# Two edge-gather layers replaced by a dense weighted adjacency, built once in DRAM and multiplied in split float32r

**Profile.** One profiled execution on the slowest core, in us unless ns is written; L12 is line 12 of the kernel. 1 busy time (PEld: TensorE's weight loads), 2 busy tenths in 40 slices (PEclk: granted clock), 3 DMA queues, 4 the chain that ended last, 5 costly groups with the idle time before them and its releaser, 6 DMA issues. The chain is left out here.

```text
span 5465.7 us, 82576 instructions
## 1 busy us (share of the span) xinstructions
PE 4126.8 (76%) x20406; PEld 3748.4 (69%) x20407; DVE 1971.9 (36%) x6176; ACT 804.9 (15%) x2094; POOL 3382.7 (62%) x3490
## 2 busy tenths in 40 slices
PE   3677777777777777778778777777877755798993
PEld 2566666666666767467777777777777734798993
DVE  4422322222223222432222222222222267566665
ACT  1101101010011010510000000000000054233331
POOL 0677777777777777067777777777777616212125
PEclk9666566565665665855555555555555565899996
DMA  4333333333333333134444444444444314221226
GB/s 132 101 104 105 104 105 104 104 105 105 105 105 104 105 104 105 43 116 120 117 121 117 120 118 117 121 117 121 117 117 138 97 53 150 87 69 54 69 60 183
DMA packets 275709, 579.22 MB, mean 106 GB/s; under 512 B 66063, under 2 KB 152960, under 8 KB 275048
## 3 DMA queue, kind: packets, MB, share of 16 engines
q0 software_dynamic: 168736, 463.09, 29.6%
q1 hardware_dynamic: 101155, 105.60, 5.9%
q10 hardware_dynamic: 5386, 6.79, 0.4%
HBM read 499.95 MB, written 75.26 MB: 105 GB/s over the span
## 5 line engine op out<-in xcount | busy, mean ns | idle before, releaser
L457 POOL DMA_INDIRECT sb_gather_rows<-h,sb_gather_idx x1612 | 1526.3, 947 | 635.2 <-issue 414.4
L457 POOL DMA_INDIRECT sb_gather_mix_rows<-h,sb_gather_mix_idx x1612 | 1547.4, 960 | 551.9 <-issue 420.5
L506 PE MATMUL ps_gather_part<-sb_gather_sel,sb_gather_rows 128*128 128x64 f32 x6448 | 1454.9, 422 | 428.9 <-DMA sb_gather_rows<-h,sb_gather_idx 396.2
L506 PEld LDWEIGHTS ps_gather_part<-sb_gather_sel,sb_gather_rows 128*128 128x128 f32 x6448 | 1406.5, 330 | 493.4 <-DVE sb_agg L603 324.8
L506 PE MATMUL ps_gather_mix_part<-sb_gather_mix_sel,sb_gather_mix_rows 128*128 128x64 f32 x6448 | 1278.6, 382 | 472.8 <-DMA sb_gather_mix_rows<-h,sb_gather_mix_idx 471.0
L506 PEld LDWEIGHTS ps_gather_mix_part<-sb_gather_mix_sel,sb_gather_mix_rows 128*128 128x128 f32 x6448 | 1230.0, 293 | 546.3 <-issue 297.1
L603 DVE TENSOR_TENSOR sb_agg<-ps_gather_part,sb_agg 128x128 f32 x403 | 117.8, 292 | 1423.9 <-PE ps_gather_part L506 1387.8
L603 DVE TENSOR_TENSOR sb_agg<-ps_gather_mix_part,sb_agg 128x128 f32 x403 | 117.8, 292 | 1350.8 <-PE ps_gather_mix_part L506 1316.6
L568 DVE TENSOR_SCALAR sb_gather_sel<-sb_iota,sb_dst,sb_ew 128x64 f32<-128x64 f32 x1616 | 414.4, 326 | 69.5 <-issue 69.4
L568 DVE TENSOR_SCALAR sb_gather_mix_sel<-sb_iota,sb_dst,sb_ew 128x64 f32<-128x64 f32 x1616 | 403.9, 328 | 75.4 <-issue 69.7
L469 ACT ACTIVATE sb_gather_idx<-sb_src 128x4 uint32 (+1 forms) x403 | 82.5, 205 | 1907.7 <-DVE sb_agg L603 1903.0
(11 more groups left out here) (238 smaller groups left out, 3785.8 us busy)
## 6 DMA issues: line engine op xcount, KB each, us to landing
sb_gather_mix_rows<-h,sb_gather_mix_idx POOLq DMA_INDIRECT x1612, 2.7
sb_gather_rows<-h,sb_gather_idx POOLq DMA_INDIRECT x1612, 2.8
expert_out<-sb_gather_xm_zeros SPq DMA_DIRECT2D x56, 256.0 KB, 3.0
sb_raw<-W POOLq DMA_DIRECT2D x14, 1024.0 KB, 7.1
sb_ex_x<-routed SPq DMA_DIRECT2D x54, 256.0 KB, 2.7
expert_out<-sb_ex_y SPq DMA_DIRECT2D x52, 256.0 KB, 2.2
h<-sb_h_tile SPq DMA_DIRECT2D x49, 128.0 KB, 1.7
h<-sb_hidden_h_tile SPq DMA_DIRECT2D x49, 128.0 KB, 1.7
```

What stands on the lines that cost most here:

```text
L457: pool.indirect_dma_start(rows[:, s, c, :], None, d.h[:, :], bass.IndirectOffsetOnAxis(ap=idx[:, s, c:c + 1], axis=0)).then_inc(gathered[s ...
L506: last = nc.tensor.matmul(part[s % 2][:, b, :], rows[:, s, c, b * P:(b + 1) * P], sel[:, s % 2, c, :], start=c == 0, stop=c == GC - 1)
```

**Timings so far.**

| | us |
|---|---|
| median of 3 runs | 5464.14 (5462.89 to 5472.56) |
| span of the profiled execution | 5465.7 |
| busy: PE | 4126.8 (76%) |
| busy: GpSimd (indirect DMA issue above all) | 3382.7 (62%) |
| busy: VectorE | 1971.9 (36%) |
| busy: ScalarE | 804.9 (15%) |
| moved by DMA | 579.22 MB, mean 106 GB/s |

**Reference program.**

```python
def _hconv(x, src, dst, ew, w1, b1, w2, b2, g, b):      # called twice, same src, dst, ew
    h = jax.nn.relu(x @ w1 + b1)
    msg = ew[:, None] * h[src]
    agg = jax.ops.segment_sum(msg, dst, num_segments=x.shape[0])
    h = agg @ w2 + b2
    return jax.nn.relu(_bn(h, g, b))

# src, dst: 2 * 100000 random edges and one loop per node, ordered by dst
xn = _layernorm(x)
x = x + _L0_gnn_ref(xn, ...) + _L0_mix_ref(xn, ...)     # two _hconv; k and v normed, q @ (k^T v), output product
x = x + _L0_ffn_ref(_layernorm(x), ...)                 # router, top 2 of 8 experts, gelu
```

**Patch.** Both gather stages go. A longer start stage finds, for every window of 3 destination nodes, its first edge (scans over the destinations, indirect DMAs, comparisons) and fetches the 128 edges from there on; the columns stage turns them into a key (destination in the window and source tile), a slot (source within its tile) and the weight. The build stage makes, for each of 2100 windows, a 128x128 matrix of weighted slots (GpSimd) and a 128x147 selection of keys (VectorE, six windows at once), multiplies them in float32 (TensorE), and ScalarE puts the result into a block of 128x49x126 that is stored to DRAM; 50 blocks, 158 MB in all. A window with more than 128 edges takes a branch that adds the rest. The keys and values work moves from the first gather stage to the build stage. Each dense stage streams the whole adjacency back in 25 sweeps of 252 destination columns and seven chunks each (49 source tiles), splits every chunk into a high part (ScalarE copy to float32r) and a low part (VectorE), and adds three float32r products (high.high, high.low, low.high) for each tile and channel half. h stays in SBUF in two parts. xT is stored to DRAM and read back.

The core of the diff (removed lines stand in the kernel above):

```diff
 W = 64
-AGW = -(-(N + W) // P) * P
+WD = 3
+KEYS = WD * NT
+PAIR = 6
+BLK = 42
+PAIRS = BLK // PAIR
+BD = BLK * WD
+NBL = 50
+AGW = NBL * BD
+NWT = 17
+NW = NWT * P
+EROWS = NCH * P + P
+FINE = 12
+TC = 7
+CHUNKS = NT // TC
+SBB = 2
+SBD = SBB * BD
+NSB = NBL // SBB
+RAW = 4
+assert BLK * NBL <= NW and AGW >= NT * P and NT % TC == 0 and FINE * GE <= NWT * P * WD
 HEADS, DH = 8, 64
 INNER = HEADS * DH
...
+            pool.wait_ge(dve_done, mark.groups)
+            pool.nop(nofuse=True)
+            for n in range(2 * NWT):
+                side, w = n // NWT, n % NWT
+                if n >= FINE:
+                    pool.wait_ge(fine_used, n - FINE + 1)
+                    pool.nop(nofuse=True)
+                pool.indirect_dma_start(fine[:, n % FINE, :], None, d.runs[side][:, :],
+                                        bass.IndirectOffsetOnAxis(ap=group_i[:, side, w:w + 1], axis=0)).then_inc(fine_got[n % FINE], 16)
+            pool.wait_ge(dve_done, mark.lows)
+            pool.nop(nofuse=True)
+            for w in range(NWT):
+                pool.indirect_dma_start(m.edges[:, w, :, :].rearrange("p e k -> p (e k)"), None, d.edges[:, :],
+                                        bass.IndirectOffsetOnAxis(ap=m.low[:, w:w + 1], axis=0)).then_inc(m.edges_got, 16)
...
-def gather_stage(nc, d, m, mix):
...
+def columns_stage(nc, d, m):
...
+                src, dst = m.edges[:, a:b, :, 0], m.edges[:, a:b, :, 1]
+                step.go(nc.vector.tensor_scalar(high[:, a:b, :], src, P.bit_length() - 1, None, ALU.logical_shift_right))
+                for w in range(a, b):
+                    step.go(nc.vector.tensor_scalar(key[:, w, :], m.edges[:, w, :, 1], m.first[:, w:w + 1], float(NT),
+                                                    ALU.subtract, ALU.mult))
+                dve.wait_ge(steps, step.n)
+                step.go(nc.vector.scalar_tensor_tensor(slot[:, a:b, :], high[:, a:b, :], -float(P), src, ALU.mult, ALU.add))
+                step(nc.vector.tensor_tensor(key[:, a:b, :], key[:, a:b, :], high[:, a:b, :], ALU.add))
+                step(nc.vector.tensor_scalar(key[:, a:b, :], key[:, a:b, :], -1.0, float(KEYS), ALU.max, ALU.min))
...
+def build_stage(nc, d, m):
...
+        keys, lanes = sb("keys", [P, KEYS], BF16), sb("lanes", [P, P])
...
+        def extras(eng, b, body, before_all, after_all):
+            many = eng.value_load(m.blk_extra[0:1, bass.ds(b, 1)], min_val=0, max_val=BLK * MOST)
+            with eng.If(many > 0):
+                before_all()
+                with eng.Fori(0, BLK) as w:
+                    more = eng.value_load(m.win_extra[0:1, bass.ds(b * BLK + w, 1)], min_val=0, max_val=MOST)
+                    with eng.If(more > 0):
+                        before = eng.value_load(m.win_before[0:1, bass.ds(b * BLK + w, 1)], min_val=0, max_val=NW * MOST)
+                        with eng.Fori(0, more) as j:
+                            body(w, j, before)
+                        eng.nop(nofuse=True)
+                    with eng.Else():
+                        eng.nop(nofuse=True)
+                    eng.nop(nofuse=True)
+                after_all()
+                eng.nop(nofuse=True)
...
+                sp.wait_ge(evacuated, b * PAIRS + (PAIRS + 2))
+                sp.dma_start(d.adj[bass.ds(b, 1), :, :, :].squeeze(0), m.stage[:, s, :, :]).then_inc(stored[s], 16)
...
+                for j in range(PAIRS):
+                    n = (s * PAIRS + j) % 2
+                    pool.wait_ge(multiplied, b * PAIRS + (j + 1))
+                    pool.nop(nofuse=True)
+                    for w in range(PAIR):
+                        at = j * PAIR + w
+                        last = pool.tensor_scalar(rows[:, n, w, :], lanes[:, :], cols[:, s, 0, at:at + 1], cols[:, s, 1, at:at + 1],
+                                                  ALU.is_equal, ALU.mult)
+                    last.then_inc(rows_ready, 1)
...
+                for j in range(PAIRS):
+                    n = (s * PAIRS + j) % 2
+                    if mix and j == 0:
+                        stage_tile(b, s)
+                    act.wait_ge(multiplied, b * PAIRS + (j + 3))
+                    if j == 0 and not is_first(b):
+                        act.wait_ge(stored[s], (b - s) * 8)
+                    to = m.stage[:, s, :, j * (PAIR * WD):(j + 1) * (PAIR * WD)].rearrange("p t (r q) -> p r q t", r=2)
+                    nc.scalar.activation(to, part[:, n, :, 0:PAIR * KEYS // 2].rearrange("p r (q t) -> p r q t", t=NT), ACT.Copy)\
+                        .then_inc(evacuated, 1)
+                    if mix and j == 2:
+                        fetch(b, s, 0)
+                    if mix and j == 3:
+                        fetch(b, s, 1)
+                    if mix and j == 4:
+                        square(b, s)
+                    if mix and j == 5:
+                        root(b, s)
...
+            def body(b, s, mix):
+                for j in range(PAIRS):
+                    n = (s * PAIRS + j) % 2
+                    g = b * PAIRS + j
+                    pe.wait_ge(picked, g + 1)
+                    pe.wait_ge(rows_ready, g + 1)
+                    pe.wait_ge(evacuated, g + 1)
+                    for w in range(PAIR):
+                        r, q = w // 3, w % 3
+                        last = nc.tensor.matmul(part[:, n, r, q * KEYS:(q + 1) * KEYS], rows[:, n, w, :], picks[:, n, w, :],
+                                                start=True, stop=True)
+                    last.then_inc(multiplied, 1)
+                    if mix and j in (0, 1):
+                        keys_values(b, s, j)
+                    if mix and j == 6:
+                        dots(b, s)
+                extras(pe, b, more, lambda: None, lambda: None)
...
+                for j in range(PAIRS):
+                    n = (s * PAIRS + j) % 2
+                    g = b * PAIRS + j
+                    dve.wait_ge(multiplied, g + 1)
+                    shape = [P, PAIR, KEYS]
+                    nc.vector.tensor_tensor(picks[:, n, :, :], keys[:, :].unsqueeze(1).to_broadcast(shape),
+                                            m.key[:, bass.ds(b * BLK + j * PAIR, PAIR)].unsqueeze(2).to_broadcast(shape),
+                                            ALU.is_equal).then_inc(picked, 1)
+                    if mix and j == 5:
+                        variance(b, s)
+                    if mix and j == 6:
+                        scale(b, s)
+                extras(dve, b, more, settled, lambda: None)
...
+def dense_stage(nc, d, m, layer):
...
+        low = sb("low", [P, RAW, SBB, TC, BD], F32R)
+        high = sb("high", [P, 2, SBB, TC, BD], F32R)
+        acc = ps("acc", [P, 2, CB, NODE_CHUNK])
...
+                    sp.wait_ge(used, q + 1)
+                    tiles_in = d.adj[bass.ds(b * SBB, SBB), :, c * TC:(c + 1) * TC, :].rearrange("b p t n -> p b (t n)")
+                    sp.dma_start(low[:, at, :, :, :].rearrange("p b t n -> p b (t n)").bitcast(F32), tiles_in).then_inc(loaded[at], 16)
...
+            def evacuate(b, s):
+                act.wait_ge(used, b * CHUNKS + (CHUNKS + RAW))
+                nc.scalar.activation(m.agg[:, :, bass.ds(b * SBD, SBD)], acc[:, s, :, 0:SBD], ACT.Copy).then_inc(evacuated, 1)
...
+                    act.wait_ge(loaded[at], (q - at) * (16 // RAW) + 16)
+                    act.wait_ge(used, q + (RAW - 1))
+                    nc.scalar.activation(high[:, to, :, :, :], low[:, at, :, :, :].bitcast(F32), ACT.Copy).then_inc(high_ready, 1)
+                    if c == 1 and n > 0:
+                        evacuate(b - 1, 1 - s)
...
+                    dve.wait_ge(high_ready, q + 1)
+                    nc.vector.tensor_tensor(low[:, at, :, :, :], low[:, at, :, :, :].bitcast(F32), high[:, to, :, :, :].bitcast(F32),
+                                            ALU.subtract).then_inc(low_ready, 1)
...
+                    pe.wait_ge(low_ready, q + 1)
+                    for t in range(TC):
+                        row = c * TC + t
+                        for half in range(CB):
+                            out = acc[:, s, half, 0:SBD].rearrange("p (b n) -> p b n", n=BD)
+                            lanes = slice(half * P, (half + 1) * P)
+                            for i, (still, moving) in enumerate(((0, high[:, to]), (0, low[:, at]), (1, high[:, to]))):
+                                last = nc.tensor.matmul(out, m.h[still][:, row, lanes], moving[:, :, t, :],
+                                                        start=row == 0 and i == 0, stop=row == NT - 1 and i == 2)
+                    last.then_inc(used, 1)
...
+def hidden_stage(nc, d, m):
...
+            w_q, w_out = sb("w_q", [P, INNER // P, C]), sb("w_out", [P, INNER // P, C])
...
+            if last_layer:
+                sp.dma_start(xT[:, :, :], d.xT.rearrange("(c p) n -> p c n", p=P)).then_inc(loaded, 16)
+                sp.wait_ge(loaded, 16)
...
+                columns_stage(nc, d, m)
```

(167 more changed lines are left out.)

591 lines of the change are left out of this document (341 added, 250 removed).

**Estimate beforehand.** GpSimd's indirect DMA issue paced the removed gathers; TensorE was to pace the dense and build stages. 5464 - 4064 + 1870 + 1260 + 60 + 110 + 15 = 4715 us; predicted 4710 us, 4350 to 5100.

**After the run.** The kernel now needs 8.2% more time.

| | before | after |
|---|---|---|
| median, us | 5467.47 (5462.89 to 5472.56, 4 runs) | 5913.1 (5908.45 to 5915.3, 4 runs) |
| span of the profiled execution, us | 5465.7 | 5913.8 |
| busy PE / GpSimd / VectorE / ScalarE, us | 4126.8 / 3382.7 / 1971.9 / 804.9 | 4089.4 / 2364.2 / 2133.9 / 1891.4 |

The kernel is slower: the ratio is 1.0819, 95% interval 1.0806 to 1.0833.

What follows compares the result with a forecast made beforehand.

Steps and rivals of the forecast that it cites:

- What is removed: Both gather stages, said to be paced by GpSimd's issue of indirect DMAs: 2068 and 1996 us, 4064 us removed.
- The dense stages: Two stages of 7350 float32r matmuls each, at 126 ns: 926 us, a little more at the start, 1870 us for two.
- The split: Dense stages: VectorE's 2.9 us per chunk, ScalarE's less, seem to keep up with 42 matmuls lasting 5.3 us.
- the strongest way to the other side: Dense stages granted the lower clock, 1.2 GHz: 1540 us each, about 5930 us in all; slower overall had chance 0.05.
- The build step: Build: 350 steps of twelve float32 matmul instructions on TensorE, 3.6 us a step, 1260 us, keys and values partly inside.
- may come to as much: Build: GpSimd's six selections a step may take as much as TensorE's 3.6 us step.
- the 300 ns for one of its matmul instructions: Build: estimated time of TensorE's 147-column float32 matmul instruction, between 237 ns for 64 columns and 712 for 512.
- Overfull windows: Build: overfull windows and the drain for them were put at 60 us.
- The start: Beginning of the kernel: the longer start and the columns stage were put at 110 us.
- The reload of xT: Reading xT back was put at 15 us.

**Why the prediction was wrong.**

The main cause of the slowdown is the build of the adjacency, paced by GpSimd: 2100 selections of 128x128, 787 ns each undisturbed and 901 on average, six to a step. With three of the six given to VectorE the kernel took 5327.47 us instead of 5913.1. The second cause are seven blocks of 42 windows in which the engines stand still for an overfull window; without their branches alone it took 5483.78 us. The prediction had the right stages, but 1320 us for a build that took 2372.

- **What is removed: right.** The gathers were taken as 4064 us; by their first and last instructions they were 4079. That GpSimd's issue of the fetches paced them, as the prediction says, no run here tests (GpSimd was busy for 1547 and TensorE for 1578 of 2068 us in the first), and the sum does not need it.
- **The dense stages: right.** 7350 float32r matmuls each at 126 ns were to make 1870 us for two. They took 903 and 986 us, sum 1889, at clock 0.98 and 0.99, with 123 ns from one matmul to the next; the second is longer by the attention output's float32 matmuls. The split kept up. The danger named as the strongest way to the other side, dense stages at the lower clock for a time of about 5930 us, did not happen, though the kernel came out at 5913: the agreement in the total is chance.
- **The build step: the term that failed.** The prediction let TensorE set the step at 3.6 us and gave GpSimd one clause ("may come to as much"), without a sum for it. The steps took 1908 us (315 to 2603 us less 380 of waiting) instead of 1260, 5.45 us each: GpSimd's 6 x 787 ns make 4.72, being held up by VectorE's key selection 0.6 to 0.7, the copy of the block's columns 0.1. TensorE needed less than priced: the 300 ns for one of its matmul instructions were 272 at the lower clock and 146 at the higher, and with GpSimd making one selection of six (the other five left undone, no overfull windows handled) a step took 3.07 us at clock 0.92. Moving three of six selections to VectorE, where each lasts about 0.35 us, took the kernel to 5327.47 us, 586 less, and under the kernel before. The trace before had a hint: GpSimd's one tensor_scalar of 128x49 took 373 ns and that of 128x8 took 242, one operation each, which drawn on to 128 columns is an estimate of about 625 ns. With compare alone on GpSimd, 596 were measured, and with compare and multiply 787.
- **Overfull windows: a mis-sized term.** 60 us were set aside; taking them out gained 429. The mistake was to count the extra edges (eleven pieces) and not the walk: one overfull window makes the build drain, and SyncE, TensorE and VectorE step through 42 windows: about 63 us of waiting on GpSimd in each of six blocks, and 73 us at the end of the last one. This stands beside the first cause: both edits together gave 4854.61 us, 1058 less than the change, against 586 (half of the selections on VectorE) and 429 (no branches for overfull windows) alone.
- **The start: undersized.** 110 us more were expected, 181 came (315 us instead of 134).
- **The hidden stage: missed.** The sum had no term for it. Norm and hidden between the two layers took 236 us instead of 152. The bias became one more float32 matmul per tile, 98 instructions in all, and the clock was at the lower level for the whole hidden stage, 634 ns for a matmul instruction that had 379.
- **The reload of xT: nothing.** From the end of the second layer to the end of the kernel both take about 1101 us.

In sum, against 4715: build steps +648, overfull windows +369 (429 less the 60 set aside), norm and hidden +84, start +71, the rest of the build +35 (2372 less 1908 and 429), dense +19, xT and the gathers -30, together +1196 of the 1198 us that were missed.

So the change failed by the way it was built and not by the idea. With three of six selections on VectorE and nothing left out, the ratio to the kernel before was 0.9752. With both faults out it was 0.8887, but that kernel leaves out the edges beyond 128 of a window, and a cheaper way to add them was not tried.

**What to carry to other kernels.**

When work moves, write the sum for every engine of the new stage, GpSimd first: an instruction with two operations on 128x128 took it 787 ns, VectorE 345, and 2100 of them are a stage. A rare case that makes the engines drain and walk a table costs by the walk, not by how rare its items are: 64 us for one extra piece of edges here. And a low clock under a stage can be the sign of a starved TensorE: when GpSimd made one selection of six instead of all six, it rose from 0.77 to 0.92 (no overfull windows handled in either). It need not be, as the last case below shows.

**What the runs showed of the hardware.**

GpSimd's instruction and VectorE's are not independent. A selection on GpSimd of 787 ns lasted 1.71 us when it began 0.03 us after VectorE's 1.08 us instruction, and the loss per step of six selections went with the length of VectorE's instruction: 0.70 us at 1.09, and 0.40 us at 0.66, when VectorE compared with a constant instead of a second tensor. The same tensor_scalar on GpSimd took 787 ns with compare and multiply and 596 ns with compare alone; the Trainium skill's GPSIMD Engine Reference (section 3.1) gives a best case of about 1.8 cycles an element at 1.2 GHz, from which one would estimate 0.19 us for 128 elements beside the dispatch, and the measured 787 ns decides.

TensorE can be busy and stay at the lower level. The hidden stage after, and its matmul's row (ns min/median/max), then that of before:

```profile
core 0: us, PE busy (x) PEld busy (x) DVE busy (x) ACT busy (x) POOL busy (x), PEclk, DMA share, GB/s
3660.00:3826.00 166.00, 154.55 (x294) 81.97 (x294) 23.89 (x60) 57.75 (x148) 2.25 (x4) 0.50 0.02 5
```

```profile
L959 PE MATMUL ps_hidden_acc<-sb_hidden_w,sb_hidden_a_tile x196: 634/634/796, 3668.2 to 3821.0; 128*128 128x256 f32 x196
```

```profile
L346 PE MATMUL ps_hidden_acc<-sb_w,sb_hidden_a_tile x196: 378/379/795, 2280.6 to 2335.1; 128*128 128x256 f32 x196
```

TensorE is busy for 154.55 of 166 us at clock 0.50 all through. In both kernels TensorE had been idle just ahead of it, for 25 us before the change and 27 us after (clock 0.67 over the last 30 us of the norm stage before, 0.59 from 3640 to 3660 us after); before the change the clock then rose to 0.96 for the hidden stage and its matmuls took 379 ns. It is no accident of one execution: the median is 634 ns in all six kernels of the experiments too. Why the level did not rise in one form of the stage and did in the other was not tried; the second dense stage has one-row bias matmuls as well and ran at 0.99.
